# Delta rule: the inverses of both slots of diagonal blocks on VectorE, each step one instruction for both

### What does this kernel compute?

```python
def _step(Sst, inputs):
    q_t, k_t, v_t, a_t, b_t = inputs
    a = a_t[:, :, None, None]
    b = b_t[:, :, None, None]
    Sk = jnp.einsum('bhde,bhe->bhd', Sst, k_t)
    delta_gated = v_t - a_t[:, :, None] * Sk
    update = b * jnp.einsum('bhd,bhe->bhde', delta_gated, k_t)
    Sst = a * Sst + update
    o_t = jnp.einsum('bhde,bhe->bhd', Sst, q_t)
    return (Sst, o_t)
S0 = jnp.zeros((B, h, d, d), dtype=x.dtype)
_, outs = jax.lax.scan(_step, S0, (qT, kT, vT, aT, bT))
```

### What was edited?

One generator `invert(step)` works on both slots: each of the 30 steps is one multiply and one subtract over `[P, 2, j, 31-j]`, on VectorE. VectorE waits for the data of both slots first. GpSimd keeps the decay rows and the scaled keys, and the semaphores between the two engines' inverses go away; the load of the next `Lg` waits on the transposes instead.

```diff
-        def invert(eng, step, slot, c0, c1, tmp):
-
-            step.done(eng.tensor_scalar(Ti[:, slot, c0:c1], Lg[:, slot, c0:c1], -1.0, None, ALU.mult))
+        def invert(step):
+
+            step.done(nc.vector.tensor_scalar(Ti[:], Lg[:], -1.0, None, ALU.mult))
             step.sync()
-            step.done(eng.memset(Ti[:, slot].rearrange("p c t -> p (c t)")[:, c0 * (HB + 1):(c1 - 1) * (HB + 1) + 1:HB + 1], 1.0))
-            for j in range(c0 + 1, HB - 1):
-                last = min(c1, j)
-                shape = [P, last - c0, HB - 1 - j]
-                made = tmp[:, 0:shape[1] * shape[2]].rearrange("p (c t) -> p c t", c=shape[1])
-                rest = Ti[:, slot, c0:last, j + 1:]
+            step.done(nc.vector.memset(Ti[:].rearrange("p k c t -> p k (c t)")[:, :, 0:HB * HB:HB + 1], 1.0))
+            for j in range(1, HB - 1):
+                shape = [P, 2, j, HB - 1 - j]
+                made = prod[:].rearrange("p k x -> p (k x)")[:, 0:2 * shape[2] * shape[3]].rearrange("p (k c t) -> p k c t", k=2, c=j)
+                rest = Ti[:, :, 0:j, j + 1:]
                 step.sync()
-                step.done(eng.tensor_tensor(made, Lg[:, slot, j, j + 1:].unsqueeze(1).to_broadcast(shape),
-                                            Ti[:, slot, c0:last, j:j + 1].to_broadcast(shape), ALU.mult))
+                step.done(nc.vector.tensor_tensor(made, Lg[:, :, j, j + 1:].unsqueeze(2).to_broadcast(shape),
+                                                  Ti[:, :, 0:j, j:j + 1].to_broadcast(shape), ALU.mult))
                 step.sync()
-                step.done(eng.tensor_tensor(rest, rest, made, ALU.subtract))
+                step.done(nc.vector.tensor_tensor(rest, rest, made, ALU.subtract))
                 yield
...
                 if g:
-                    sp.wait_ge(inverse[slot], g)
+                    sp.wait_ge(tt_ready[slot], g)
...
                 keys(n)
-                pool.wait_ge(gs_in[1], n * 16 + 16)
-                if n:
-                    pool.wait_ge(tt_ready[1], n)
-                for _ in invert(nc.gpsimd, step, 1, 0, HB if real(n + 1) else SPLIT, prod[:, 1]):
-                    pass
-                step.sync()
-                pool.sem_inc(inverse[1], 1)
                 if real(n + 1):
                     decays(n + 1)
...
                     turn(b, 0)
-                    dve.wait_ge(inverse[1], n)
                     turn(b, 1)
...
-                    dve.wait_ge(gs_in[0], n * 16 + 16)
-                    work = invert(nc.vector, step, 0, 0, HB, prod[:, 0])
+                    for slot in range(2):
+                        dve.wait_ge(gs_in[slot], n * 16 + 16)
+                    work = invert(step)
...
-                    if not real(n + 1):
-                        dve.wait_ge(gs_in[1], n * 16 + 16)
-                        for _ in invert(nc.vector, step, 1, SPLIT, HB, prod[:, 0]):
-                            pass
-                        if real(b):
-                            update(b)
+                    if real(b) and not real(n + 1):
+                        update(b)
                     step.sync()
-                    dve.sem_inc(inverse[0], 1)
```

More of the change, by code:

```diff
@@ L360, in stage_delta_net @@
                  "kno_ready kn_ready km_ready vT_made vT_ready decay_made decay_ready qk_made k_ready qk_used "
-                 "dve_step pool_step lo_made lo_ready cross_made r_ready hi_made u_ready o_made o_ready osq_ready st_ready st_made var_ready "
+                 "dve_step lo_made lo_ready cross_made r_ready hi_made u_ready o_made o_ready osq_ready st_ready st_made var_ready "
                  "std_ready yg_ready yT_made yT_ready wo_made x_used set_ready").split()
         m = {n: s.sem(n) for n in names}
-        g_out, gs_in, inverse, tt_ready = ([s.sem(f"{n}{i}") for i in range(2)] for n in ("g_out", "gs_in", "inverse", "tt_ready"))
+        g_out, gs_in, tt_ready = ([s.sem(f"{n}{i}") for i in range(2)] for n in ("g_out", "gs_in", "tt_ready"))
         block = ctx.enter_context(nc.Block())
@@ L374, in half @@
             return slice(b * S, (b + 1) * S)
-        def invert(eng, step, slot, c0, c1, tmp):
-            step.done(eng.tensor_scalar(Ti[:, slot, c0:c1], Lg[:, slot, c0:c1], -1.0, None, ALU.mult))
+        def invert(step):
+            step.done(nc.vector.tensor_scalar(Ti[:], Lg[:], -1.0, None, ALU.mult))
             step.sync()
-            step.done(eng.memset(Ti[:, slot].rearrange("p c t -> p (c t)")[:, c0 * (HB + 1):(c1 - 1) * (HB + 1) + 1:HB + 1], 1.0))
-            for j in range(c0 + 1, HB - 1):
-                last = min(c1, j)
-                shape = [P, last - c0, HB - 1 - j]
-                made = tmp[:, 0:shape[1] * shape[2]].rearrange("p (c t) -> p c t", c=shape[1])
-                rest = Ti[:, slot, c0:last, j + 1:]
+            step.done(nc.vector.memset(Ti[:].rearrange("p k c t -> p k (c t)")[:, :, 0:HB * HB:HB + 1], 1.0))
[3 more added lines that the diff above has]
+                rest = Ti[:, :, 0:j, j + 1:]
                 step.sync()
-                step.done(eng.tensor_tensor(made, Lg[:, slot, j, j + 1:].unsqueeze(1).to_broadcast(shape),
-                                            Ti[:, slot, c0:last, j:j + 1].to_broadcast(shape), ALU.mult))
+                step.done(nc.vector.tensor_tensor(made, Lg[:, :, j, j + 1:].unsqueeze(2).to_broadcast(shape),
+                                                  Ti[:, :, 0:j, j:j + 1].to_broadcast(shape), ALU.mult))
                 step.sync()
-                step.done(eng.tensor_tensor(rest, rest, made, ALU.subtract))
+                step.done(nc.vector.tensor_tensor(rest, rest, made, ALU.subtract))
                 yield
-        SPLIT = 6
         @block.sync
@@ L756, in _ @@
         def _(pool):
-            step = Chain(pool, m["pool_step"])
             def decays(n):
```

### What did one profiled run look like?

One profiled execution on the slowest core, in us unless ns is written; L12 is line 12 of the kernel. 1 busy time (PEld: TensorE's weight loads), 2 busy tenths in 40 slices (PEclk: granted clock), 3 DMA queues, 4 the chain that ended last, 5 costly groups with the idle time before them and its releaser, 6 DMA issues. The chain is left out here.

```text
span 2256.7 us, 35485 instructions
## 1 busy us (share of the span) xinstructions
PE 1576.9 (70%) x12899; PEld 1095.5 (49%) x12899; DVE 1115.9 (49%) x2407; ACT 645.0 (29%) x1287; POOL 476.6 (21%) x474
## 2 busy tenths in 40 slices
PE   5995658596846433799992688886599999578008
PEld 3663346373826223455651466665377676433003
DVE  2112685767674356000103477776345456544981
ACT  2432423232221000112111256654222222223631
POOL 0000170615240000123121366663000000000510
PEclk9997766758565555899995899998799999779559
DMA  5662100101010000434222122220300100000001
GB/s 171 221 222 72 29 11 5 35 2 38 2 38 2 24 16 17 147 80 109 65 59 56 43 60 59 63 65 29 135 20 19 38 20 22 17 0 0 0 0 37
DMA packets 117146, 115.67 MB, mean 51 GB/s; under 512 B 45866, under 2 KB 98355, under 8 KB 116020
## 3 DMA queue, kind: packets, MB, share of 16 engines
q1 hardware_dynamic: 98100, 89.04, 13.3%
q10 hardware_dynamic: 12800, 16.78, 2.2%
q0 software_dynamic: 6144, 8.39, 2.0%
HBM read 74.34 MB, written 31.46 MB: 47 GB/s over the span
## 5 line engine op out<-in xcount | busy, mean ns | idle before, releaser
L2261 POOL TENSOR_SCALAR ff_u<-ff_u 128x2048 f32<-128x2048 f32 x6 | 34.5, 5748 | 558.4 <-ACT ff_u L2234 558.4
L1625 ACT ACTIVATE ca_prob<-ca_lg,ca_nmx 128x256 f32<-128x256 f32 x256 | 127.0, 497 | 60.0 <-DVE ca_nmx L1717 57.9
L1556 PE MATMUL ca_ps<-ca_kT,ca_qm 128*128 128x256 f32 x512 | 124.4, 398 | 25.1 <-DVE ca_nmx L1717 20.9
L1659 POOL TENSOR_TENSOR ca_prob<-ca_prob,ca_rinv 128x1024 f32<-128x1024 f32 x64 | 119.8, 1893 | 97.9 <-DVE ca_rinv L1699 97.9
L1556 PEld LDWEIGHTS ca_ps<-ca_kT,ca_qm 128*128 128x128 f32 x512 | 98.5, 198 | 47.5 <-DVE ca_nmx L1717 22.0
L1358 PE MATMUL ex_ps_h<-ex_xiT,ex_w 128*128 128x512 f32 x256 | 114.2, 605 | 9.5 <-DMA ex_b<-in_L_ffn_b_dram 9.5
L1369 PE MATMUL ex_ps_y<-ex_w,ex_hT 128*128 128x256 f32 x512 | 120.1, 388 | 0.9 <-ACT ex_hT L1395 0.9
L1709 DVE CUSTOM_DVE_ANT_0 ca_lg<-ca_ps,ca_amb 128x256 f32<-128x256 f32 x256 | 93.0, 420 | 33.2 <-ACT ca_prob L1625 25.2
L1369 PEld LDWEIGHTS ex_ps_y<-ex_w,ex_hT 128*128 128x128 f32 x512 | 95.8, 192 | 21.9 <-issue 9.6
L578 PE MATMUL dn_ps<-dn_vt,dn_TT 32*32 32x16 f32 x1024 | 28.6, 209 | 101.1 <-DVE dn_TT L882 101.1
L1336 POOL DMA_INDIRECT moe_out_scr<-ex_yg,moe_idx_tab x32 | 50.4, 1575 | 211.3 <-DVE ex_yg L1416 204.0
(11 more groups left out here) (330 smaller groups left out, 3644.9 us busy)
## 6 DMA issues: line engine op xcount, KB each, us to landing
ex_w<-in_L_ffn_W_dram SPq DMA_DIRECT2D x16, 1024.0 KB
xa_ctxT<-in_ctxT_dram SPq DMA_DIRECT2D x32, 256.0 KB, 3.5
xa_ctxN<-in_ctx_dram SPq DMA_DIRECT2D x16, 512.0 KB, 6.7
kT_scr<-xa_kT ACTq DMA_DIRECT2D x16, 512.0 KB, 5.0
v_scr<-xa_v ACTq DMA_DIRECT2D x16, 512.0 KB, 5.8
ca_kT<-kT_scr SPq DMA_DIRECT2D x32, 256.0 KB, 2.7
ca_v<-v_scr SPq DMA_DIRECT2D x32, 256.0 KB, 2.6
sa_vs<-sa_v SPq DMA_DIRECT2D x16, 512.0 KB, 5.5
```

What stands on the lines that cost most here:

```text
L1556: mm = nc.tensor.matmul(ps[:, 2 * f + r // 2, (r % 2) * S2:(r % 2 + 1) * S2], qm[:, p, f, 2 * r:2 * r + 2], kT[:, p, f, :], start=True, st ...
L1625: ins = nc.scalar.activation(prob[:, p, r], lg[:, p, r], ACT.Exp, bias=nmx[:, p, r:r + 1], accum_out=sums[:, p, r:r + 1])
L1659: nc.gpsimd.tensor_tensor(half, half, rinv[:, p, f * 4:f * 4 + 4].unsqueeze(2).to_broadcast([P, 4, S2]), ALU.mult).then_inc(m["prob_ready" ...
```

### What were the times without the change?

| what | value |
|---|---|
| median of 3 runs | 2261.2 us |
| the profiled execution: time, span | 2258.6 us, 2256.7 us |
| granted TensorE clock, mean | 0.813 |
| busy PE | 1576.9 us (70%) |
| busy DVE (VectorE) | 1115.9 us (49%) |
| busy ACT (ScalarE) | 645.0 us (29%) |
| busy POOL (GpSimd) | 476.6 us (21%) |

### What happened to the run time?

The edit cost 0.95% of the run time.

The changed kernel takes 2282.28 us (median of 7 runs, 2273.58 to 2289.98) against 2261.2 us. The ratio to the kernel before is 1.0095, 95% interval 1.0072 to 1.0119: it is about 21 us slower, in the direction that was forecast and at about three and a half times the forecast size. The profiled execution took 2276.72 us, with a span of 2274.9 us against 2256.7 us.

The account below looks back on a forecast made before the run. The prediction took the delta-rule stage to be bound by the chain of inversion, transposes and low solve. Its group terms, +2.0 +3.2 +3.5 -2.9, summed to +5.8 us, giving 2267 us, range 2258 to 2273.

Parts of the forecast that it names:

- The fused inversion alone costs about 33.6 us: VectorE's inversion in each group: sixty fused instructions over 19,840 elements, with gaps, first copy and memset, take about 33.6 us.
- VectorE starts some 5 us later, because it waits for the second slot's data: Start of the inversion: VectorE must now wait for slot 1's data, which comes some 5 us behind slot 0's.
- The rows inside the inversion cost 5 us a group: GpSimd's decay rows, about 8.4 us, run inside the inversion instead of following it; the inversion is charged 5 us.
- The second transpose ends 3.2, 4.4 and 4.7 us later: End of VectorE's second transpose in groups 0, 1 and 2: later by 3.2, 4.4 and 4.7 us.
- The undisturbed convolution gives back 1.2 us a group, because TensorE then sets the residual: Convolution in the first three groups, no longer beside decay rows: gives back only about 1.2 us each, TensorE setting the residual.
- The last group gains 2.9 us: Last group, without decay rows: first transpose at 688.7 us against 691.62 us, so 2.9 us gained.
- The strongest way to the other side: Fused instructions slip between GpSimd's accesses, losing 1 us instead of 5: sum -6, time 2255 us; chance of faster 0.12.

### Why was the prediction wrong in size?

The main cause of the slowdown is that GpSimd's decay rows for the next group moved from behind the inversion, where they ran beside the convolution, into the middle of it. Nothing but putting them back behind the inversion brought the kernel from 2282.28 to 2259.44 us, level with the kernel before (ratio 0.9995, 0.9979 to 1.001); with no rows made at all after the first group it took 2258.59 us. The forecast had most of this cost in its sum. What it had wrong is the stretch behind the second transpose, where it expected TensorE's solve to give time back and the solve took more.

Point by point:

- *The fused inversion alone costs about 33.6 us.* Right. In the last group, where no rows run, inversion, update and both transposes took 38.6 us, and 33.6 + 1.2 + 3.8 is 38.6. The fixed cost per instruction was read as 0.16 us. The Trainium skill has this cost, in "VectorE: DVE Perf Modes", section "The TRN2 errata — SBUF-src ops pay a fixed extra latency per instruction", as about 150 cycles at 0.96 GHz, which by my estimate is 0.156 us; the trace agrees.
- *VectorE starts some 5 us later, because it waits for the second slot's data.* Right: 8.1 to 8.8 us after the last Gram product, against 2.7 to 3.8.
- *The rows inside the inversion cost 5 us a group.* Nearly: four fused instructions lasted 8.62 us instead of 2.6, so 6.0 us, and 5.8 to 5.9 us came back when the rows were made after the inversion. Over three groups the term was some 3 us too small. The blocked VectorE instructions lasted about as long as one decay row each (8.69 us for four). The Trainium skill says in "SBUF — State Buffer", section "SBUF: two separate sides", that the pair of ports which VectorE and GpSimd share is an exclusive lock held for a whole instruction, and that a VectorE instruction with two SBUF inputs needs it against a GpSimd instruction that reads SBUF. The trace agrees: four rows, four blocked instructions of 1.92, 2.23, 2.23 and 2.24 us.
- *The second transpose ends 3.2, 4.4 and 4.7 us later.* Nearly: 3.9, 4.6 and 5.2 us, counted from the last Gram product. With the last group, the part of the sum on VectorE came to 11.0 us, where the forecast had 9.4.
- *The undisturbed convolution gives back 1.2 us a group, because TensorE then sets the residual* (VectorE's subtraction of the cross term, which the high solve waits for). This is the step that failed. The stretch from the second transpose to the first outputs did not shrink by 1.2 us but grew by 2.2, 1.4 and 1.5 us, a miss of 8.8 us over three groups. I had followed the first residual, which does come 0.7 us sooner after the second transpose in group 0, and not TensorE's queue, which runs both cross terms before the high solve. Before, the low solve of slot 0 ran while VectorE waited for GpSimd. With both transposes back to back its 3.6 us lie on the path; TensorE starts them 1.8 us before the second transpose ends, and a wait of 0.8 us for the residual falls away, so by this estimate group 0 loses about 1.0 us. The rest of its 2.2 us is taken up by gaps of 1.3 us in TensorE's solve, in which it waited for nothing that the trace shows (0.4 and 0.6 us in the next two groups); where they come from stays open. With the first transpose held back in the kernel before, and nothing else changed, that stretch grew by 0.9, 1.2 and 1.4 us; that kernel lost 8.2 us in all, the larger part of it because its second transpose ended about 2 us later in each of three groups.
- *The last group gains 2.9 us.* Up to its second transpose it gained 2.7 us; from there to the end of the stage it was another 2.2 us shorter, which makes 5.0. That last part has nothing to do with the inversion: the same 28 matmuls before VectorE's last addition kept TensorE busy for 8.84 us instead of 11.06, at a mean granted clock of 0.66 (window 759.8 to 769.9 us) instead of 0.52 (740.2 to 752.5 us). In the forecast's terms it is luck.
- *The strongest way to the other side: the short instructions slip between GpSimd's and lose 1 us.* Refuted: the four blocked instructions lost 6.0 us, and even 240-element instructions, with the slots inverted one after the other, lasted 1.99 us beside a row instead of 0.41.

The forecast sum was +5.8 us. In the stage of the profiled execution it is 6.6 + 6.0 + 8.7 - 5.0 = 16.3 us, and another 1.0 us lies ahead of it. Of the 10.5 us between 5.8 and 16.3, the stretch behind the second transpose makes 8.8. The rest up to the 21 us between the medians shows in no trace: the profiled execution, at 2276.72 us, was among the faster of runs that spread over 16 us. The longer runs have the lower mean granted clock of TensorE (0.815 in the run of 2273.58 us, 0.808 in that of 2289.98 us); what lowers it stays open. Of the 22.8 us that came back in the median when the rows were made after the inversion, the traces show 19.6 us at the end of the stage.

### What carries over to other kernels?

When work leaves an engine, ask what that engine will then do sooner and beside what: here freeing GpSimd let its next job start 24 us earlier in group 0, in the middle of the one chain that bounds the stage. An instruction of GpSimd that can meet VectorE should be made to wait for a stretch in which VectorE has slack: with the decay rows made after the inversion the kernel was level with the one before, so the move itself gained nothing. And a wait that a change removes may have been hiding another engine's work: follow that engine's queue to the end of the stage, not only to its next handover.

### What did the runs show of the hardware that was not expected?

A stretch was longer where TensorE was fast early in it. From the first outputs to the next group's last Gram product the changed kernel takes 49.9 us in groups 0 and 2 but 48.0 us in group 1; with the decay rows made after the inversion it is 48.0 us in all three. Busy time and granted clock in group 0 of the changed kernel, by stretches (us, PE, PEld, DVE, ACT and POOL busy, clock as a share of 2.4 GHz):

```profile
383.80:388.20 4.40, 4.40 (x14) 1.82 (x12) 4.33 (x4) 2.22 (x5) 2.11 (x1) 1.00 0.00 0
388.20:392.90 4.70, 0.16 (x1) 0.02 (x1) 3.58 (x6) 3.71 (x6) 1.74 (x2) 0.82 0.00 0
392.90:397.40 4.50, 4.49 (x6) 1.44 (x6) 0.00 (x0) 0.78 (x1) 0.00 (x0) 0.50 0.00 0
```

and the same work with the decay rows made after the inversion:

```profile
381.20:385.20 4.00, 4.00 (x7) 1.48 (x6) 3.97 (x4) 1.39 (x3) 2.79 (x2) 0.50 0.00 0
385.40:387.70 2.30, 2.30 (x7) 0.77 (x6) 2.30 (x5) 1.96 (x4) 0.58 (x1) 1.00 0.00 0
387.70:388.90 1.20, 0.04 (x1) 0.00 (x0) 0.12 (x1) 1.20 (x3) 0.00 (x0) 1.00 0.00 0
388.90:391.20 2.30, 2.25 (x6) 0.87 (x6) 0.00 (x0) 0.82 (x1) 0.00 (x0) 1.00 0.00 0
```

In the changed kernel TensorE does its first decay products at the full 2.4 GHz, is done early, idles 4.5 us for ScalarE, and does the last two products at 1.2 GHz in 4.5 us. In the other it starts at 1.2 GHz, idles only 1.2 us, keeps the full clock and does the same two in 2.3 us. The changed kernel's group 2 has the same wait of 4.5 us. So has group 0 of the kernel before, which takes 49.3 us, so this does not come with the change alone. Against the kernel before it comes to 0.6 us of group 0 and 1.9 us of group 2. No run changed TensorE's clock alone, so that the early speed is the reason is argued and not shown.
